# The preparation of a cross attention, moved from a stage of its own into the filling turns of the attention's software pipeline

**Profile.** One profiled execution on the slowest core, in us unless ns is written; L12 is line 12 of the kernel. 1 busy time (PEld: TensorE's weight loads), 2 busy tenths in 40 slices (PEclk: granted clock), 3 DMA queues, 4 the chain that ended last, 5 costly groups with the idle time before them and its releaser, 6 DMA issues. The chain is left out here.

```text
span 1684.8 us, 39516 instructions
## 1 busy us (share of the span) xinstructions
PE 1573.7 (93%) x13863; PEld 1289.2 (77%) x13867; DVE 1372.9 (81%) x2432; ACT 1224.8 (73%) x3987; POOL 716.6 (43%) x1078
## 2 busy tenths in 40 slices
PE   6789999999999999999999998279999999997997
PEld 3568888878888878888888886258888888886786
DVE  4769999989999999999999996436776776775776
ACT  2569999989999989999999996156666666664210
POOL 3246666666666666666666664131101011110210
PEclk8899999999999999999999999579999999999899
DMA  4001111111101111111101110320000000000000
GB/s 144 32 19 46 47 47 47 36 43 47 47 32 47 47 47 32 47 47 47 48 32 47 47 47 1 128 98 2 1 0 0 0 0 0 0 0 1 13 19 19
DMA packets 16235, 59.31 MB, mean 35 GB/s; under 512 B 2104, under 2 KB 6336, under 8 KB 15168
## 3 DMA queue, kind: packets, MB, share of 16 engines
q1 hardware_dynamic: 16192, 58.76, 10.4%
HBM read 56.66 MB, written 2.10 MB: 35 GB/s over the span
## 5 line engine op out<-in xcount | busy, mean ns | idle before, releaser
L480 PE MATMUL bank<-x_high,w_high 128*128 (+1 forms) x512 | 228.0, 445 | 11.4 <-POOL w_low L325 11.1
L480 PE MATMUL bank<-x_high,w_low 128*128 (+1 forms) x512 | 204.1, 399 | 0.0
L480 PE MATMUL bank<-x_low,w_high 128*128 (+1 forms) x512 | 203.2, 397 | 0.0
L325 POOL TENSOR_TENSOR w_low<-head_weights,w_high 128x1024 fp32r<-128x1024 f32 x64 | 153.5, 2398 | 5.1
L847 DVE SCALAR_TENSOR_TENSOR k_chan<-bank,head_weights,k_chan 128x504 f32<-128x504 f32 (+2 forms) x192 | 139.9, 729 | 3.9 <-ACT k_chan L676 1.6
L335 POOL CAST o_high<-o_chan 128x512 fp32r<-128x512 f32 x64 | 39.1, 612 | 243.7 <-DVE o_chan L881 243.7
L847 DVE SCALAR_TENSOR_TENSOR w_chan<-bank,head_weights,w_chan 128x504 f32<-128x504 f32 (+2 forms) x192 | 139.2, 725 | 4.1 <-ACT w_chan L676 4.1
L847 DVE SCALAR_TENSOR_TENSOR q_chan<-bank,head_weights,q_chan 128x504 f32<-128x504 f32 (+2 forms) x192 | 139.3, 725 | 2.1 <-ACT q_chan L676 1.9
L847 DVE SCALAR_TENSOR_TENSOR v_chan<-bank,head_weights,v_chan 128x504 f32<-128x504 f32 (+2 forms) x192 | 138.3, 720 | 0.1
L480 PEld LDWEIGHTS bank<-x_high,w_high 128*128 128x128 f32 x512 | 98.5, 192 | 27.1 <-issue 13.4
L480 PEld LDWEIGHTS bank<-x_high,w_low 128*128 128x128 f32 x512 | 97.8, 191 | 23.2
(11 more groups left out here) (249 smaller groups left out, 5397.3 us busy)
## 6 DMA issues: line engine op xcount, KB each, us to landing
head_weights<-in_w_heads SPq DMA_DIRECT2D x64, 648.5 KB, 3.9
x_all<-in_x SPq DMA_DIRECT2D x4, 512.0 KB, 8.6
Wo<-in_Wo SPq DMA_DIRECT2D x1, 2048.0 KB, 11.3
prep_raw<-in_xWq SPq DMA_DIRECT2D x2, 1024.0 KB, 6.9
prep_Wo<-in_xWo SPq DMA_DIRECT2D x2, 1024.0 KB, 9.7
experts<-in_experts SPq DMA_DIRECT2D x1, 2048.0 KB
out<-x_all SPq DMA_DIRECT2D x16, 128.0 KB, 1.7
prep_raw<-in_xWk SPq DMA_DIRECT2D x1, 1024.0 KB, 8.6
```

The source lines that it names most:

```text
L325: pool.tensor_tensor(w_low[par][:], hw[par][:, 0:W_F2], w_high[par][:], ALU.subtract).then_inc(S["w_low_s"], 1)
L480: last = pe.matmul(bank[:], weights[par][:, cols], inputs[:, turn, kk, :], start=(kk + i == 0), stop=(kk == KH - 1 and i == 2))
```

**Starting point.**

| what | value |
|---|---|
| median of three runs | 1687.03 us (1684.32 to 1688.88) |
| profiled execution | 1686.59 us, its span 1684.8 us |
| PE busy, DVE busy, ACT busy, POOL busy | 1573.7, 1372.9, 1224.8, 716.6 us |
| mean granted clock of TensorE | 0.965 |

**Task.**

```
x = x + _L0_attn_ref(_layernorm(x), ...)
# cross attention, h = _layernorm(x), c = ctx_1024, one sequence of 64 tokens at a time
q = rmsnorm((h @ Wq).reshape(B, Sq, H, D), gq)
k = rmsnorm((c @ Wk).reshape(B, Skv, H, D), gk)
v = (c @ Wv).reshape(B, Skv, H, D)
attn = softmax(einsum('bqhd,bkhd->bhqk', q, k) * scale)
x = x + einsum('bhqk,bkhd->bqhd', attn, v).reshape(B, Sq, H * D) @ Wo
x = x + _L0_ffn_ref(_layernorm(x), ...)
```

**Patch.**

`cross_prep_block` goes. `cross_block` does its work in four steps, `before(0)` ahead of the first filling turn to `before(3)` ahead of the first turn of the loop, on every engine in its own order. Wk and Wq come as four quarters, one quad of heads each, through two buffers that lie in the memory of the experts' weights (whose own load now waits for the last of them); Wv and Wo likewise through two more. Turn b = -3 waits for quarter 0 and group 0 alone, each later one for one quarter more. The norm is taken for the first group and then for the other twelve pairs, with Ln and Exp in place of Sqrt and a reciprocal, and the turned x and context and the products of Wv and Wo pass through PSUM banks of the pipeline.

```diff
-def cross_prep_block(nc, sems, ins, c_view, x_all, xT_all, ctx_all, ctxT, gqk, Wq, Wk, WvWo, ident):
...
-def cross_block(nc, sems, x_all, xT_all, ctx_all, ctxT, gqk, Wq, Wk, WvWo, ident, moments, rstd, prefetch, prefetched):
+def cross_block(nc, sems, ins, c_view, x_all, xT_all, ctx_all, ctxT, gqk, Wq, Wk, WvWo, ident, moments, rstd, staging,
+                prefetch, prefetched):
...
+        HALF = (1 + KH) * G
+        raw_qk = [staging[:, n * HALF:(n + 1) * HALF] for n in range(2)]
+        raw_vo = [sb(f"raw_vo{n}", [P, QH * CDIM + QH * HID]) for n in range(2)]
+        xn = staging[:, 2 * HALF:2 * HALF + NP * HID].rearrange("p (q c) -> p q c", q=NP)
...
+        def run_units(body, eng, before):
+
+            before(0)
             body(-3, -3, live=1)
+            before(1)
             body(-2, -2, live=2)
+            before(2)
             body(-1, -1, live=3)
+            before(3)
...
+            def load_qk(quad):
+                sp.dma_start(raw_qk[quad % 2], ins["xWkq"][quad]).then_inc(qk_in[quad % 2], 16)
+
+            def load_vo(quad):
+                sp.dma_start(raw_vo[quad % 2][:], ins["xWvo"][quad]).then_inc(vo_in[quad % 2], 16)
+
+            sp.dma_start(ctx_all[:, 0:NP, :], c_view[:, 0:NP, :]).then_inc(ctx_in[0], 16)
+            load_qk(0)
+            sp.dma_start(gq_gk[:], ins["gq_gk"]).then_inc(gains_in, 16)
+            load_qk(1)
+            sp.dma_start(ctx_all[:, NP:PAIRS, :], c_view[:, NP:PAIRS, :]).then_inc(ctx_in[1], 16)
+            load_vo(0)
+            load_vo(1)
+            sp.wait_ge(qk_low, 1)
+            load_qk(2)
+            sp.wait_ge(qk_low, 2)
+            load_qk(3)
+            sp.wait_ge(product_x, 2)
+            load_vo(2)
+            sp.wait_ge(product_x, 4)
+            load_vo(3)
+            sp.wait_ge(qk_low, QUADS)
+            sp.wait_ge(xT_x, GROUPS)
...
-            pool.wait_ge(consts_set, CONSTS)
-            split_pair(0, 0)
-            keep_ctx(0, 0)
-            run_units(body, pool)
+            def low_parts(quad):
+                pool.wait_ge(qk_high, 2 * quad + 1)
+                pool.tensor_tensor(Wk_low[:, quad, :], raw_qk[quad % 2][:, 0:G], Wk_high[:, quad, :], ALU.subtract)\
+                    .then_inc(Wk_low_s, 1)
+                pool.wait_ge(qk_high, 2 * quad + 2)
+                pool.wait_ge(Wk_low_s, quad + 1)
+                pool.tensor_tensor(Wq_low[:, :, quad, :], raw_qk[quad % 2][:, G:HALF].rearrange("p (k c) -> p k c", k=KH),
+                                   Wq_high[:, :, quad, :], ALU.subtract).then_inc(qk_low, 1)
+
+            def before(step):
+                low_parts(step)
+                if step == 0:
+                    pool.wait_ge(consts_set, CONSTS)
+                    pool.wait_ge(xT_kept, KH)
+                    pool.wait_ge(ctx_kept, 1)
+                    split_pair(0, 0)
+                    pool.wait_ge(ctx_in[0], 16)
+                    keep_ctx(0, 0)
+                if step == 3:
+                    pool.wait_ge(xT_kept, KH * GROUPS)
+                    pool.wait_ge(ctx_kept, GROUPS)
+                    pool.wait_ge(ctx_in[1], 16)
+
+            run_units(body, pool, before)
...
+            def turn_ctx(g):
+                pe.wait_ge(ctx_in[min(g, 1)], 16)
+                for p in range(NP):
+                    last = pe.transpose(pc(bank5, p), ctx_all[:, g * NP + p, :], ident)
+                last.then_inc(ctx_x, 1)
+
+            def turn_x(g):
+                pe.wait_ge(xn_s, g + 1)
+                for kk, bank in enumerate((bank6, bank1)):
+                    for p in range(NP):
+                        last = pe.transpose(pc(bank, p), xn[:, p, kk * P:(kk + 1) * P], ident)
+                last.then_inc(xT_x, 1)
+
+            def products(quad, half, bank):
+                pe.wait_ge(vo_in[quad % 2], 16 * (quad // 2 + 1))
+                for n in range(2):
+                    h = 2 * half + n
+                    last = pe.matmul(bank[:, n * HID:(n + 1) * HID], raw_vo[quad % 2][:, h * CDIM:(h + 1) * CDIM],
+                                     raw_vo[quad % 2][:, QH * CDIM + h * HID:QH * CDIM + (h + 1) * HID], start=True, stop=True)
+                last.then_inc(product_x, 1)
+
+            def before(step):
+                if step == 0:
+                    turn_ctx(0)
+                    turn_x(0)
+                if step == 1:
+                    pe.wait_ge(ctx_kept, 1)
+                    turn_ctx(1)
+                    pe.wait_ge(xT_kept, KH)
+                    turn_x(1)
+                    pe.wait_ge(ctx_kept, 2)
+                    products(0, 0, bank5)
+                    pe.wait_ge(xT_kept, 2 * KH)
+                    products(0, 1, bank6)
+                if step == 2:
+                    pe.wait_ge(product_low, 1)
+                    turn_ctx(2)
+                    pe.wait_ge(product_low, 2)
+                    turn_x(2)
+                    pe.wait_ge(ctx_kept, 3)
+                    products(1, 0, bank5)
+                    pe.wait_ge(xT_kept, 3 * KH)
+                    products(1, 1, bank6)
+                    pe.wait_ge(product_low, 3)
+                    turn_ctx(3)
+                    pe.wait_ge(product_low, 4)
+                    turn_x(3)
+                    pe.wait_ge(xT_kept, 4 * KH)
+                if step == 3:
+                    pe.wait_ge(ctx_kept, 4)
+                    products(2, 0, bank5)
+                    products(2, 1, bank6)
+                    pe.wait_ge(S["pc_late_low_s"], done(0))
+                    products(3, 0, bank1)
+                    pe.wait_ge(product_low, 5)
+                    products(3, 1, bank5)
+                    pe.wait_ge(product_low, 2 * QUADS)
+                pe.wait_ge(qk_low, step + 1)
...
+            def deviation(pairs_of, n):
+                act.wait_ge(ln_moments, n)
+                act.activation(lnv[:, pairs_of], moments[:, pairs_of, 1], ACT.Ln, bias=eps[:]).then_inc(ln_log, 1)
+                act.wait_ge(ln_log, n)
+                act.activation(rstd[:, pairs_of], lnv[:, pairs_of], ACT.Exp, scale=-0.5).then_inc(ln_rstd, 1)
+
+            def keep_ctxT(g):
+                act.wait_ge(ctx_x, g + 1)
+                act.copy(ctxT[:, g * G:(g + 1) * G], bank5[:]).then_inc(ctx_kept, 1)
+
+            def keep_xT(g):
+                act.wait_ge(xT_x, g + 1)
+                for kk, bank in enumerate((bank6, bank1)):
+                    act.copy(xT_all[:, kk, g * G:(g + 1) * G], bank[:]).then_inc(xT_kept, 1)
+
+            def high_parts(quad):
+                act.wait_ge(qk_in[quad % 2], 16 * (quad // 2 + 1))
+                act.copy(Wk_high[:, quad, :], raw_qk[quad % 2][:, 0:G]).then_inc(qk_high, 1)
+                act.copy(Wq_high[:, :, quad, :], raw_qk[quad % 2][:, G:HALF].rearrange("p (k c) -> p k c", k=KH))\
+                    .then_inc(qk_high, 1)
+
+            def product_high_part(quad, half, bank):
+                n = 2 * quad + half
+                act.wait_ge(product_x, n + 1)
+                act.copy(WvWo_high[:, n * G:(n + 1) * G], bank[:]).then_inc(product_high, 1)
+
+            def before(step):
+                if step == 0:
+                    keep_ctxT(0)
+                    deviation(slice(0, NP), 1)
+                    high_parts(0)
+                    keep_xT(0)
+                    deviation(slice(NP, PAIRS), 2)
+                if step == 1:
+                    act.wait_ge(gains_done, 1)
+                    high_parts(1)
+                    keep_ctxT(1)
+                    keep_xT(1)
+                    product_high_part(0, 0, bank5)
+                    product_high_part(0, 1, bank6)
+                if step == 2:
+                    high_parts(2)
+                    keep_ctxT(2)
+                    keep_xT(2)
+                    product_high_part(1, 0, bank5)
+                    product_high_part(1, 1, bank6)
+                    keep_ctxT(3)
+                    keep_xT(3)
+                if step == 3:
+                    high_parts(3)
+                    product_high_part(2, 0, bank5)
+                    product_high_part(2, 1, bank6)
+                    product_high_part(3, 0, bank1)
+                    product_high_part(3, 1, bank5)
...
+            def statistics(first, last_one, n):
+                for p in range(first, last_one):
+                    dve.bn_stats(stats_all[:, p, :], x_all[:, p, :]).then_inc(ln_stats, 1)
+                for p in range(first, last_one):
+                    dve.wait_ge(ln_stats, p + 1)
+                    last = dve.bn_aggr(moments[:, p, :], stats_all[:, p, :])
+                last.then_inc(ln_moments, 1)
+
+            def normalise(g):
+                dve.wait_ge(ln_rstd, min(g, 1) + 1)
+                if g >= 1:
+                    dve.wait_ge(xT_x, g)
+                for p in range(NP):
+                    q = g * NP + p
+                    last = dve.tensor_scalar(xn[:, p, :], x_all[:, q, :], moments[:, q, 0:1], rstd[:, q:q + 1],
```

(69 more changed lines are left out.)

**Effect.** Run time stayed within half a per cent, down by 0.28%.

The changed kernel takes 1682.33 us (median of 13 runs, 1677.14 to 1685.30) against 1686.95 us before (13 runs, 1681.99 to 1689.37). The ratio is 0.9972 with a 95% interval of 0.9963 to 0.9981: 4.7 us faster, between 3.2 and 6.2.

What follows compares the result with a forecast made beforehand. No engine was taken as full; a chain bounds the kernel. Turn -3 starts 27 us sooner, steps between turns return 22, so turn 0 begins 5 to 6 us sooner: 1681.5 us, between 1674 and 1689.

Steps and rivals of the forecast that it cites:

- The first projection at 14 us: Turn -3's first projection was put at 14 us after the start of the preparation's transfers, 27 us sooner than before.
- The chain named for it: Ahead of turn -3: quarter context, norm of four pairs, quarter Wk and Wq (POOL 3.4 us), two ACT copies, first-pair split (2.5).
- 22 of 27 us come back: Between the filling turns: the preparation's later steps add 4, 10 and 7 to 8 us, returning 22 of 27 us.
- The filling turns keep their 20 us: Turns -3 to -1: the three filling turns themselves were to take 20 us, as in the kernel before.
- The result is how much sooner turn 0 begins: From turn 0 both kernels do the same work, so the gain equals turn 0's lead, 5 to 6 us.
- The way to the other side: TensorE stays at clock 0.50 into the loop, before(2) costs 16 instead of 10; kernel takes 1689 us; slower had 0.13.
- faster by over 0.3%: Outcome for the whole kernel's time: faster than before by more than 0.3%, chance 0.54.
- within the 0.3% that had 0.33: Outcome for the whole kernel's time: within 0.3% of the kernel before, chance 0.33.

**Why the prediction was nearly right.**

- **The main cause.** The kernel is 4.7 us faster because the first turn of the cross attention's loop, turn 0, begins 6.4 us sooner after the first transfer (55.0 in place of 61.4 us; turns -3 to -1 ahead of it fill the pipeline), at the end of a preparation with a shorter chain: it starts on a quarter of the context and the weights, and has no barrier behind it, no Sqrt and one table load of ScalarE in place of three; how much each of these gives was not told apart. It is not because the preparation runs beside the filling turns. With all four steps put ahead of the turns, turn -3 began after 33.3 us in place of 41.4, turn 0 after 49.4, and the kernel took 1679.0 us against 1685.1.
- **The first projection at 14 us.** It came at 12.9, and at 12.6 to 15.5 over the five profiles with this order. The chain named for it began with the context, expected after about 4 us. The context came after 2.7, and in this profile the path began elsewhere: at the quarter of Wk and Wq, whose high part started after 5.9 us. Behind it stood that high part (0.6), POOL's two subtractions (3.8 with the gap between them, 3.4 forecast) and the split of the first pair (2.5, as forecast). Where the weights came early enough for POOL's subtractions to meet the norm (5.1 us after the start), the norm took 4.5 us in place of 1.4 and was the path instead, and the projection came at 15.5.
- **22 of 27 us come back.** The rest of the preparation, put between the filling turns in three steps, was to cost 4, 10 and 7 to 8 us; the intervals between the turns grew by 4.2, 9.3 and 8.6, 22.2 of 28.5 us. The banks shared by the turned groups and the products are part of it: with two free banks for the products the second of these steps was 2.0 us shorter. ScalarE's copies are probably another: with its high parts of two quarters, 1.6 us each, made by POOL, that step was 1.6 us shorter, though a shorter norm (3.41 in place of 4.49 us) may have given some of it.
- **The filling turns keep their 20 us: this step failed.** The 20.0 us of before held half clock, here in its turns -3 and -2 (the third number from the end of a line is the granted clock):

```profile
1114.70:1121.50 6.80, 4.21 (x9) 2.82 (x9) 0.79 (x2) 2.80 (x18) 2.75 (x8) 0.50 0.62 264
1121.50:1128.90 7.40, 6.47 (x33) 5.11 (x33) 1.93 (x4) 3.26 (x19) 0.00 (x0) 0.59 0.00 0
```

  At full clock the same three turns take 16.1 us, as the profile with all steps ahead of the turns shows; and in the kernel before, with extra transposes on TensorE ahead of turn -3, that turn ran at 1.00 and took 4.9 us in place of 6.8. Interleaving gave that away, for the clock sank while TensorE waited on the steps (to 0.50 between 1109 and 1118 us, behind two products and their waits). With extra transposes on TensorE in the waits of the second and third step between the turns, the way from turn -3 to turn 1 was 4.0 us shorter, 2.7 of them ahead of turn 0; the one execution of that kernel took 1682.4 us, so that a gain in time is not shown. So the cost I put down to the steps alone was partly clock. That the sum came out even so is luck: the turns of before hold 3.9 us of half clock and those of the changed kernel at least 2.7 ahead of turn 0, and the two nearly cancel.
- **The result is how much sooner turn 0 begins: too simple by 1.6 us.** Six of turn 0's nine projections still ran at half clock (0.79 us for the first, against 0.50), so it took 8.0 us in place of 6.6, and a later turn lost 0.25: the lead was 4.8 us at the last projection, the measured 4.7.
- **The way to the other side did not come about.** With a low clock into the loop, the step ahead of turn -1 was to cost 16 us and the kernel to take 1689; the step cost 9.3, and the low clock ended within turn 0.
- **Size.** Forecast 1681.5, measured 1682.33 us. The chance put on faster by over 0.3% was the highest, 0.54; the ratio of 0.9972 is 0.28%, just short of that and within the 0.3% that had 0.33.

What stays open: turns and lead are read from one profile of each kernel, and the tail differs between profiles of one code. From the last projection to the first expert product it took 31.6 us before, 33.1 in the kernel before with extra transposes in TensorE's waits, and 31.6 to 34.1 in six profiles of changed kernels. The first two differ by the clock: 15 to 18 us behind the last projection it stood at 1.00 in one and 0.55 in the other, and an output product took 0.28 or 0.41 us. The changed kernel had 0.56 there and 33.1 us. The changed kernel's profile lost 3.0 us of its 4.8 between the last projection and the last expert product in that way (a lead of 1.7 us is left there); the medians of 13 runs, 4.6 us apart, did not. Nor do the medians show the 7 us by which the kernel with all steps ahead of the turns leads the changed one at the last projection (1679.0 and 1682.3 us, beside a before of 1685.1 and 1687.0). Its profile is the fastest of its seven executions, with the highest mean clock (0.972, the others 0.968 to 0.971), and that of the changed kernel the slowest of 13; whether its turns ran at full clock in the other six is not known.

The Trainium skill says on the page "TensorE: Matmul & The Clock Gate", section "What's actually happening", that the number of matmuls that run before the clock rises varies between runs of one kernel. The traces show the like for a fall: behind the last projection, in equal code, the clock was 0.55 in one profile of the old order where it was 1.00 in the other, and the drain differed by 1.5 us.

**What to carry to other kernels.**

Moving a preparation into the filling turns of a pipeline need not hide any of it: where each turn's engines wait for one another, a step set between two turns is added to them. Here the way from turn -3 to turn 0 took 42.2 us with three steps between the turns; in one block ahead of them the same steps took 20.4 (33.3 - 12.9) and the turns 16.1, together 36.5, at full clock. Take the gain from the finer grain of the preparation, and try it in one block ahead of the turns as well: turn 0 came after 49.4 against 55.0 us in the two profiles, though the times of the two orders are not told apart. Read the granted clock before taking a turn's length as fixed: three turns of 20.0 us were 16.1 at full clock.

**What the runs showed of the hardware.**

POOL held DVE up: the norm of the tokens on DVE grew long beside POOL's subtractions, while those kept their 1.3 and 2.35 us. This line of the changed kernel, asked by source, gives count, and minimum, median and maximum in ns of one operation of the norm:

```profile
L1807 DVE TENSOR_SCALAR experts<-x_all,moments,rstd x16: 400/412/2571, 1078.8 to 1109.4; 128x256 f32<-128x256 f32 x16
```

One such operation (128x256 float32, from SBUF to SBUF) takes 400 ns alone and up to 2571 ns when it meets POOL's subtraction of 2.35 us. DVE's subtractions that read a PSUM bank were not held: ahead of the loop's first turn three of them took 1.89 us together beside POOL's 2.35 us, and one alone takes 0.69.

```profile
1125.24 1.89 DVE L1814 TENSOR_TENSOR WvWo_low<-x_bank,WvWo_high 128x512 fp32r<-128x512 f32 x3 [1.43 <-ACT WvWo_high L1695]
1125.27 2.35 POOL L1492 TENSOR_TENSOR Wq_low<-experts,Wq_high 128x1024 fp32r<-128x1024 f32 x1
```

Ahead of the first filling turn it was a matter of which came first: where the weights came early, that turn began 2.6 us later (15.5 against 12.9). The Trainium skill's page "SBUF — State Buffer", section "SBUF: two separate sides", says that the two engines share one pair of ports, locked by whichever starts first for the whole of its instruction, for DVE operations in a two-port mode or with two inputs in SBUF. The traces agree: the norm's longest operation, 2.57 us, is a little under POOL's 2.35 us and its own 0.40 together, and making POOL wait for the norm brought four operations back to 1.38 us.

The clock fell in different places of equal code. Between two profiles of the old order, with the same code behind the last projection, it was 1.00 in one and 0.55 in the other for 3 us, which cost the drain 1.5 us.
